# Who adds the partial values and rounds the next weights in a switch-head attention layer: GpSimd, or VectorE and ScalarE

## The edit

VectorE adds the partial values of a tile in two chains instead of three, six multiply-additions instead of five, and adds the two sums into `val` itself. ScalarE scales two experts of a tile instead of three, and rounds the next head's weights (`round_o`, `round_v`, `round_qk`) between the units 4 to 7 and 10 of the turn stage. GpSimd keeps the subtractions, the scatters and the gathers, in whole blocks of eight; the gathers count on one semaphore for each batch and pass, and the last ones stand between the output additions of the two batches.

```diff
...
@@ -621,6 +620,7 @@
         SPLITS = 2
         PARTS = 3
         RING = 3
+        CHAINS = 2
         sparse = ExitStack()
         ctxT = sb(sparse, "ctxT", [P, S])
         rows = sb(sparse, "rows", [P, TB, 2, P])
@@ -645,8 +645,8 @@
         ADDED = [[(2, 0), (3, 1)], [(2, 0), (3, 1), (1, 2)]]
 
 
-        VALUE_ADDED = [(4, 0), (5, 1), (6, 2), (7, 0), (3, 1)]
-        part_v = sb(sh, "part_v", [P, RING, PARTS, P])
+        VALUE_ADDED = [(4, 0), (5, 1), (6, 0), (7, 1), (2, 0), (3, 1)]
+        part_v = sb(sh, "part_v", [P, RING, CHAINS, P])
         neg_max = sb(sh, "neg_max", [P, TB])
         row_sum = sb(sh, "row_sum", [P, TB])
         row_inv = sb(sh, "row_inv", [P, TB])
...
@@ -690,8 +688,8 @@
         mix_high = sem("mix_high")
         stored_low = sem("stored_low")
         stored_high = sem("stored_high")
-        gathered1 = sem("gathered1")
-        gathered2 = sem("gathered2")
+        gathered1 = [sem(f"gathered1_{b}") for b in range(B)]
+        gathered2 = [sem(f"gathered2_{b}") for b in range(B)]
         out_ready = sem("out_ready")
         out_scaled = sem("out_scaled")
         out_chain = sem("out_chain")
@@ -711,7 +709,8 @@
         LAG = 2
 
 
-        LATE_VALUES = {1: [0], 3: [1], 5: [2], 6: [3, 4]}
+        ADDS = E - CHAINS
+        LATE_VALUES = {u: [u - 1] for u in range(1, ADDS + 1)}
         PIECES = [slice(0, GT), slice(GT, TB - 1), slice(TB - 1, TB)]
         VP = len(PIECES)
 
...
@@ -808,7 +797,8 @@
                     h = G // NGS
                     need(sp, mix_low, G + 1)
                     need(sp, mix_high, G + 1)
-                    need(sp, gathered2, 16 * NT * (h - 1))
+                    for done in gathered2:
+                        need(sp, done, 16 * TB * (h - 1))
                     rows_of = out_sorted[h % 2][G % NGS * GS * P:(G % NGS + 1) * GS * P, :]
                     sp.dma_start(rows_of.rearrange("(j p) d -> p j d", p=P),
                                  attn[:, stage_of(G), :].rearrange("p (j d) -> p j d", d=D)).then_inc(
...
@@ -881,18 +862,8 @@
                         nc.gpsimd.tensor_tensor(flat3(wo_lo)[:, cols], flat(raw)[:, cols], f32(flat3(wo_hi)[:, cols]),
                                                 ALU.subtract).then_inc(o_split, 1)
 
-                def merge_values(h, b, t):
-                    n = b * TB + t
-                    a0, a1, a2 = (part_v[:, n % RING, j, :] for j in range(PARTS))
-
-                    pool.wait_ge(xv_done, h * NT + n + 1)
-                    nc.gpsimd.tensor_tensor(val[:, t, :], a0, a1, ALU.add).then_inc(val_chain, 1)
-                    pool.wait_ge(val_chain, h * NT + n + 1)
-                    nc.gpsimd.tensor_tensor(val[:, t, :], val[:, t, :], a2, ALU.add).then_inc(val_merged, 1)
-
-                def merge_outputs():
-                    pool.wait_ge(gathered2, 16 * SH * NT)
-                    for n in range(NT):
+                def merge_outputs(b):
+                    for n in range(b * TB, (b + 1) * TB):
                         row = acc[:, n, :]
 
                         pool.wait_ge(out_done, 2 * n + 2)
@@ -905,10 +876,8 @@
                             else:
                                 ins.then_inc(out_merged, 1)
 
-                def scatters(h, b):
-
-                    if h == SH:
-                        return
+                def scatter(h, b):
+
                     if h == 0 and b == 0:
                         pool.wait_ge(cleared, 32)
                     for t in range(TB):
@@ -919,58 +888,57 @@
                                 out=ctx_sorted[h % 2],
                                 out_offset=bass.IndirectOffsetOnAxis(ap=slot[:, s, h, b * TB + t:b * TB + t + 1], axis=0),
                                 in_=rows[:, t, s, :], in_offset=None).then_inc(scattered, 16)
-                            yield
-
-                def additions(h, b):
-
-                    tiles = gathers(h, b)
-                    if not tiles:
-                        return
-                    source = tiles[0][0]
-                    pool.wait_ge(stored_low, 16 * NGB2 * (source + 1))
-                    pool.wait_ge(stored_high, 16 * NGB2 * (source + 1))
-                    need(pool, gathered2, gathered_before(h, b))
-                    for s, done in enumerate((gathered1, gathered2)):
-                        if s == 1:
-                            pool.wait_ge(gathered1, gathered_before(h, b) + 16 * len(tiles))
-                        for _, n in tiles:
-                            nc.gpsimd.indirect_dma_start(
-                                out=acc[:, n, :], out_offset=None, in_=out_sorted[source % 2],
-                                in_offset=bass.IndirectOffsetOnAxis(ap=slot[:, s, source, n:n + 1], axis=0),
-                                compute_op=ALU.add).then_inc(done, 16)
-                            yield
+
+                def gather(h, b, s):
+
+                    pool.wait_ge(stored_low, 16 * NGB2 * (h + 1))
+                    pool.wait_ge(stored_high, 16 * NGB2 * (h + 1))
+                    if s == 0:
+                        need(pool, gathered2[b], 16 * TB * h)
+                    else:
+                        pool.wait_ge(gathered1[b], 16 * TB * (h + 1))
+                    for n in range(b * TB, (b + 1) * TB):
+                        nc.gpsimd.indirect_dma_start(
+                            out=acc[:, n, :], out_offset=None, in_=out_sorted[h % 2],
+                            in_offset=bass.IndirectOffsetOnAxis(ap=slot[:, s, h, n:n + 1], axis=0),
+                            compute_op=ALU.add).then_inc((gathered1, gathered2)[s][b], 16)
+
+                def split_next(h):
+                    for n in range(PC):
+                        cols = slice(n * BANK, (n + 1) * BANK)
+                        pool.wait_ge(v_hi_split, (h + 1) * PC + n + 1)
+                        nc.gpsimd.tensor_tensor(flat(wv_lo)[:, cols], flat(raw)[:, cols], f32(flat(wv_hi)[:, cols]),
+                                                ALU.subtract).then_inc(v_split, 1)
+                    pool.wait_ge(qk_hi_split, h + 2)
+                    nc.gpsimd.tensor_tensor(flat(wqk_lo), flat(wqk), f32(flat(wqk_hi)), ALU.subtract).then_inc(qk_split, 1)
 
                 for h in range(H):
                     for b in range(B):
-                        before = (h, 0) if b == 1 else (h - 1, 1)
-                        moves = itertools.chain(scatters(*before) if before[0] >= 0 else (), additions(h, b))
-
-                        def move(n):
-                            for _ in itertools.islice(moves, n):
-                                pass
-
-                        move(8)
-                        for t in range(TB - 1):
-                            merge_values(h, b, t)
-                            if t < TB - 2:
-                                move(2)
-                        if b == 0 and h > 0 or h == H - 1:
-                            wo = h - 1 + b
-                            split_o_hi(wo)
-                            move(2)
-                            merge_values(h, b, TB - 1)
-                            split_o_lo(wo)
-                        else:
-                            move(6)
-                            merge_values(h, b, TB - 1)
-                        if b == 1 and h < H - 1:
-
-                            pool.wait_ge(xv_ready, (h + 1) * NT)
-                            split_v(pool, h + 1)
-                            pool.wait_ge(turn_ready, (h * B + 1) * TURNS + QU)
-                            split_qk(pool, h + 1)
-                        move(2 * SCATTERS + 2 * NT)
-                merge_outputs()
+                        if (h, b) == (H - 1, 1):
+                            break
+                        if (h, b) > (0, 0):
+                            scatter(*((h, 0) if b == 1 else (h - 1, 1)))
+                        if h > 1:
+                            gather(h - 2, b, 0)
+                        if b == 1:
+                            split_next(h)
+                        elif h > 0:
+                            split_o_lo(h - 1)
+                        if (h, b) == (H - 1, 0):
+                            gather(h - 2, 1, 0)
+                            gather(h - 2, 0, 1)
+                            gather(h - 2, 1, 1)
+                        elif h > 1:
+                            gather(h - 2, b, 1)
+                gather(H - 2, 0, 0)
+                gather(H - 2, 1, 0)
+                split_o_lo(H - 1)
+                gather(H - 2, 0, 1)
+                pool.wait_ge(gathered2[0], 16 * TB * (H - 1))
+                merge_outputs(0)
+                gather(H - 2, 1, 1)
+                pool.wait_ge(gathered2[1], 16 * TB * (H - 1))
+                merge_outputs(1)
 
             @block.tensor
             def _(pe):
@@ -1003,7 +971,7 @@
                         pe.wait_ge(turn_done, (h * B + b) * TURNS + QU)
                     else:
 
```

(72 more changed lines are left out.)

## The program it belongs to

```python
B, S, D = (2, 512, 256)      # written so; x has 2 x 1024 tokens of 256 here
H, E, P, K = (8, 8, 128, 2)
gate_v = _get_sel_gate(x, sel_v_w, rs)     # [B,S,H,E], two of eight experts are nonzero
gate_o = _get_sel_gate(x, sel_o_w, rs)
q = jnp.einsum('bsd,hpd->bhsp', x, q_w.reshape(H, P, D))
k = jnp.einsum('bsd,hpd->bhsp', x, k_w.reshape(H, P, D))
xv = jnp.einsum('bsd,hedp->bshep', x, v_w.reshape(H, E, D, P))
v = jnp.einsum('bshep,bshe->bhsp', xv, gate_v)
att = jax.nn.softmax(jnp.einsum('bhqp,bhkp->bhqk', q, k) * SCALE, axis=-1)
ctx = jnp.einsum('bhqk,bhkp->bqhp', att, v)
weighted = ctx[:, :, :, None, :] * gate_o[..., None]
out = jnp.einsum('bshep,hepd->bsd', weighted, o_w.reshape(H, E, P, D))
```

## The kernel as it stood

| | before |
|---|---|
| median of 3 runs | 1490.99 us (1487.6 to 1491.06) |
| the profiled execution | 1490.55 us, span 1488.8 us |
| TensorE (PE) busy | 1326.5 us, 89% |
| VectorE (DVE) busy | 917.3 us, 62% |
| ScalarE (ACT) busy | 673.0 us, 45% |
| GpSimd (POOL) busy | 939.5 us, 63% |
| mean granted TensorE clock | 0.937 of full speed |

### Profiler output for the unedited kernel

How to read it: one execution, slowest core, us unless ns; L and a number is a source line. 1 busy time by engine, 2 the same in 40 slices (tenths; PEclk the granted TensorE clock), 3 DMA queues, 4 the chain that set the end, 5 groups by cost and what they waited for, 6 DMA issues and landing times. The chain is left out here.

```text
span 1488.8 us, 19806 instructions
## 1 busy us (share of the span) xinstructions
PE 1326.5 (89%) x6922; PEld 1105.3 (74%) x6922; DVE 917.3 (62%) x1725; ACT 673.0 (45%) x1382; POOL 939.5 (63%) x954
## 2 busy tenths in 40 slices
PE   8069999999997999799979997999799848869898
PEld 7048778888886888688868886888688736657788
DVE  4966566676755575557555755575557416569952
ACT  4015355454644464445444644464446315335452
POOL 3301555446878877887788788778878678861500
PEclk9679999999998999899989998999899979977899
DMA  6150011404363536353635453545355844120000
GB/s 178 45 152 25 29 45 41 151 20 136 67 174 51 156 78 164 50 158 84 157 54 154 96 146 54 154 102 140 52 149 124 218 62 69 25 68 1 15 15 29
DMA packets 166375, 137.14 MB, mean 92 GB/s; under 512 B 12645, under 2 KB 161413, under 8 KB 166277
## 3 DMA queue, kind: packets, MB, share of 16 engines
q1 hardware_dynamic: 126852, 91.81, 20.1%
q0 software_dynamic: 39424, 44.07, 16.8%
HBM read 74.98 MB, written 60.82 MB: 91 GB/s over the span
## 5 line engine op out<-in xcount | busy, mean ns | idle before, releaser
L937 POOL DMA_INDIRECT acc<-out_sorted,slot x224 | 348.1, 1554 | 112.1 <-DMA acc<-out_sorted,slot 54.5
L1345 DVE SCALAR_TENSOR_TENSOR part_v<-pair,gates_v,part_v 128x128 f32<-128x128 f32 x640 | 181.2, 344 | 188.3 <-ACT part_v L1223 188.0
L918 POOL DMA_INDIRECT ctx_sorted<-rows,slot x224 | 218.8, 977 | 76.6 <-issue 58.9
L1223 ACT ACTIVATE part_v<-pair,gates_v 128x128 f32<-128x128 f32 x384 | 116.2, 365 | 258.1 <-PE pair L1012 231.8
L1367 DVE TENSOR_TENSOR attnT_lo<-turn,attnT_hi 128x512 fp32r<-128x512 f32 x256 | 175.1, 689 | 81.6 <-ACT attnT_hi L1247 80.9
L1247 ACT ACTIVATE attnT_hi<-turn 128x512 fp32r<-128x512 f32 x256 | 150.9, 597 | 101.7 <-PE turn L1055 99.6
L889 POOL TENSOR_TENSOR val<-part_v 128x128 f32<-128x128 f32 x128 | 79.7, 623 | 143.7 <-DVE part_v L1345 142.9
L1072 PE MATMUL ctxp<-attnT_hi,val_hi 128*128 128x512 f32 x256 | 125.3, 489 | 46.3 <-DVE val_lo L1356 45.9
L1012 PE MATMUL pair<-wv_hi,yT_hi 128*128 128x512 f32 x512 | 162.9, 399 | 0.0
L1012 PE MATMUL pair<-wv_lo,yT_hi 128*128 128x512 f32 x512 | 162.9, 400 | 0.0
L1012 PE MATMUL pair<-wv_hi,yT_lo 128*128 128x512 f32 x512 | 161.5, 397 | 0.0
(11 more groups left out here) (284 smaller groups left out, 3033.5 us busy)
## 6 DMA issues: line engine op xcount, KB each, us to landing
out_sorted<-attn SPq DMA_DIRECT2D x70, 512.0 KB, 5.3
sorted_ctx<-ctx_sorted SPq DMA_DIRECT2D x70, 256.0 KB, 4.3
raw<-in_L_ffn_v_w_dram SPq DMA_DIRECT2D x16, 512.0 KB, 5.5
raw<-in_L_ffn_o_w_dram SPq DMA_DIRECT2D x8, 1024.0 KB
ctx_sorted<-zeros SPq DMA_DIRECT2D x2, 2560.0 KB, 13.2
ctx_sorted<-rows,slot POOLq DMA_INDIRECT x224
acc<-out_sorted,slot POOLq DMA_INDIRECT x224, 4.1
acc<-in_x_dram SPq DMA_DIRECT2D x4, 512.0 KB, 5.2
```

The source lines that it names most:

```text
L918: nc.gpsimd.indirect_dma_start(out=ctx_sorted[h % 2], out_offset=bass.IndirectOffsetOnAxis(ap=slot[:, s, h, b * TB + t:b * TB + t + 1], ax ...
L937: nc.gpsimd.indirect_dma_start(out=acc[:, n, :], out_offset=None, in_=out_sorted[source % 2], in_offset=bass.IndirectOffsetOnAxis(ap=slot[ ...
L1223: nc.scalar.activation(part_v[:, n % RING, e, :], value_banks(t)[:, e * P:(e + 1) * P], ACT.Copy, scale=gates_v[:, n, h, e:e + 1]).then_in ...
L1345: ins = nc.vector.scalar_tensor_tensor(out=part_v[:, n % RING, j, :], in0=value_banks(t)[:, e * P:(e + 1) * P], scalar=gates_v[:, n, h, e: ...
```

## Timing with the edit

New time over old: 0.9543, so faster.

| | before | after |
|---|---|---|
| median | 1490.35 us (1487.6 to 1491.06) | 1421.84 us (1421.34 to 1422.2) |
| the profiled execution, span | 1488.8 us | 1420.4 us |
| mean granted TensorE clock | 0.937 | 0.958 |

The ratio is 0.9543, with a 95% interval of 0.9527 to 0.956: 68 us faster, against 64 us forecast.

What follows compares the result with a forecast made beforehand. TensorE was taken to bound the head stages, waiting almost only for the values' last low half. 1491 - 43 - 11 - 13 + 6 gave about 1430, leaned to 1427 us, between 1406 and 1452.

Steps and rivals of the forecast that it cites:

- the five gaps of 42.9 us: Head stages, 240 to 1163 us: TensorE's five waits for the last low half of the values, 42.9 us, would go.
- 11 us of slow matmuls: Behind each TensorE wait, two units at about 2.2 us instead of 1.14; 2.2 us a time, 11 in all, would go.
- the sum's place in GpSimd's order: GpSimd's merge of the eighth value tile stands behind gathers and a 3.22 us landing wait, so TensorE resumes 8.50 us late.
- each stage pays 0.3 to 0.6 us: In a fourth of a turn stage ScalarE has two 0.60 us copies per unit against TensorE's 1.14; 5 to 9 us in all.
- the last head gives back only 12 to 15 us: Merged outputs come some 12 to 15 us sooner relative to the last head's start, not the 23 of TensorE's waits there.
- GpSimd's later gathers: Last head: the second half's last eight gathers, 15 us and a landing, stand between output merges; TensorE's outputs wait there.
- VectorE keeps up with a multiply-addition and a sum more per tile: Values and scores: VectorE gains a 0.34 us multiply-add and an addition per tile, staying under TensorE's 4.2 us per tile.
- The forecast's price of 6: The sum's term for ScalarE's extra copies in the turn stages, put at 5 to 9 us in all and entered as 6.
- its last head's 13 us: The sum's term for the last head's gain, 13 us, from merged outputs coming 12 to 15 us sooner.
- its lean to 1427: The final forecast for the whole kernel, set slightly lower than the sum's about 1430 us.
- The strongest way to the other side: ScalarE's copies and VectorE's additions pace all sixteen turn stages, 5 us each and more, giving about 1500; slower given 0.03.

## Afterwards

### Why the prediction was right, and which of its steps were not

The change took the time from 1490 to 1422 us; 1427 was forecast, in a range of 1406 to 1452.

The main cause of the gain: before, GpSimd's in-order program from the last value sum of a head's first stage to that of its second took 77 us, against TensorE's 68.2 us for a stage, so TensorE stood for 8.6 us once a head, in five heads, and ran slowly behind it. In the last head such a sum, reached late by GpSimd, kept ScalarE standing for 23.54 us and TensorE for 23.1. With the sums alone moved the kernel took 1460 us, and the gaps were gone. But VectorE's sums read both operands from SBUF. Where they meet GpSimd's row of roundings and subtractions in the value phase (values and scores alternate), they do not end before the row does: one addition took 8.81 us instead of 0.28. In the turn stage the same addition took 0.78 us beside such a row. Moving the rounding to ScalarE takes some 4 of the 9 us of that row away and lets the rest start only in the turn stage, behind ScalarE's copies. With the rounding alone moved the kernel took 1486 us, and with the whole change but the rounding's move 1481, against 1422. The 29 and 2 us of the single moves don't add up to 68: some 37 us come only in the whole change. It also has two chains instead of three and whole blocks of gathers; no run has both moves without these, so their share of the 37 us is not known.

Point by point:

- That the five gaps of 42.9 us go, with 11 us of slow matmuls behind them: right. In those five stages the excess over a stage without a gap was 54.1 us (395.4 less five times 68.25), the forecast's 54, and none of it is left.
- That this followed from the sum's place in GpSimd's order: only half right. With the last sum put ahead of six gathers, and nothing else changed, the kernel took 1491 us and a head still 147 us; with 9 us of rounding taken off GpSimd the gap did not shrink. What counts is GpSimd's work between two sums that TensorE must have: a new place for one sum and less work elsewhere both left too much of it somewhere.
- That each stage pays 0.3 to 0.6 us because ScalarE's extra copies take more than TensorE's unit of 1.14 us, 5 to 9 us in all: the size was low and the mechanism missed. A stage pays 0.8 us, 11.5 us up to the last head (54.1 less the 42.6 by which that head starts sooner). The trace shows 0.74 us of it as one wait a stage, behind a VectorE subtraction that takes 1.40 us instead of 0.55 while GpSimd subtracts. With the rounding one unit later that subtraction was back at 0.55 us and the wait gone, though two other VectorE instructions were then held up and the time stayed at 1421 us. In the changed kernel, from 240 to 1130 us, no wait of TensorE is put down to ScalarE.
- That the last head gives back only 12 to 15 us: mis-sized by half, it gave 27.2. The waits of 23.1 us in its second stage went with the slow matmuls behind them: that stage's turn stage came 28.1 us sooner after its start. The forecast then took 8 to 11 us of it back for GpSimd's later gathers. They cost less: one stall of 11.3 us in the outputs, where the kernel before already had 4.4 and 3.1 us of waits. From the turn stage's start to the last output addition the time grew by 1.7 us only, from 82.7 to 84.4. The head's first stage gained the remaining 0.8.
- That VectorE keeps up with a multiply-addition and a sum more per tile: right in the changed kernel, where the median of 128 sums is 0.28 us and the longest 0.81, and where TensorE never waits for them. It was right only because the rounding moved too, which the forecast did not give as a condition: with the rounding back on GpSimd a sum in the first stage of a head took up to 8.88 us, and the kernel 1481.
- The sum: 54.1 and 27.2 us gained, 11.5 and 1.3 paid, about 68.5 us. The forecast's price of 6 was low by 5.5 us and its last head's 13 us by 14, two misses of opposite sign; its own sum was 1430, 8 us too slow, and its lean to 1427, for which it gave no reason, left 5. That the forecast came so near is in part luck.

The strongest way to the other side, a turn stage paced by ScalarE and VectorE at 5 us each, did not come: the cost was 0.8 us a stage.

What stays open is how the 0.8 us of a stage divide between ScalarE's copies and held VectorE instructions beyond the 0.74 us wait. With the rounding back on GpSimd, and its row held until VectorE's instructions with two SBUF operands were done, second stages took 68.0 us against 69.0, which takes both away at once.

### What to carry to other kernels

Where an engine runs a fixed program of unlike jobs, measure its own time between two results that the critical engine needs, waits included, and compare it with the critical engine's time for that stretch: load taken away outside the stretch gains nothing, and a new order inside a full program moves the gap. Before an elementwise instruction goes from GpSimd to VectorE, look where its operands lie and what GpSimd will be doing then, and time such a meeting in the phase where it will stand. Two moves that each look small can be worth most together, so a part is priced with the other part in place, too.

### What the runs showed of the hardware

A VectorE addition of 128x128 with both operands in SBUF took 0.28 us alone and 8.81 us when it began 0.8 us into a row of eight GpSimd instructions with two SBUF operands; it ended 0.16 us behind the row's last one. Such additions took 5.39 and 6.22 us beside rows of four, and ended 0.16 us behind each. There the held time follows the row, not the size of the addition. All of these stood in the value phase. In the turn stage of the very kernel with the 8.81 us, beside rows of eight as unbroken, the addition took 0.78 us and a subtraction of 128x384 1.55 us instead of 0.55. What makes the difference no run here shows. VectorE's multiply-additions with one operand in PSUM stayed at 0.33 to 0.35 us in the kernel with the rows of four, and the median sum stayed at 0.28 us there and in the changed kernel, where GpSimd issues scatters and gathers beside most of them. With the rounding on ScalarE, which put GpSimd's subtractions into the turn stage, the additions that met them took 0.79 to 1.14 us, also where the four subtractions stood unbroken for 5.08 us.

The Trainium skill, in "GPSIMD Engine Reference", section "Key points", says that GpSimd shares its SBUF interfaces with VectorE and contends with instructions in a 2-port mode or with two SBUF inputs. The traces agree for two SBUF inputs: 8.81 us instead of 0.28 in the value phase, 0.78 in the turn stage.

Behind a gap of 8.50 us TensorE's first matmul took 0.80 us instead of 0.48; the granted clock was 0.50 of full speed from 774.8 to 778.4 us in the kernel before, the level of 1.2 GHz, and 1.00, the level of 2.4 GHz, from 779 us on, as it had been from 750 to 766 us ahead of the gap. That made each gap cost about 10.8 us (54.1 over five) instead of 8.6.
